# Attention values of half a group in one block every second step, and the last output products in the order in which their banks come free

### Which function is being tuned?

```python
# --- layer 1 (layers 2 and 3 have the same form; 2 without rel_h, rel_w)
qkv = x.reshape(B, S, C) @ qkv_w.T + qkv_b
attn = jnp.einsum('bqc,bkc->bqk', q * scale, k)
attn = (attn.reshape(B * nh, h, w, h, w) + rel_h[:, :, :, :, None] + rel_w[:, :, :, None, :]).reshape(B * nh, S, S)
attn = jax.nn.softmax(attn, axis=-1)
out = jnp.einsum('bqk,bkc->bqc', attn, v)
return out @ proj_w.T + proj_b
...
x = x + _L1_conv_ref(_gn(x), ...)
```

### Which lines change?

`quarter_at` becomes `halves_at`: a half is done whole, both pieces, in step 9+2h (kind 1) or 7+2h (kind 2), and the step after it has none. In the tail of layer 3 the output products of `c` = 2, 3 wait for VectorE's first copy alone and stand ahead of the wait for ScalarE's second copy. The number of instructions and the data they read and write are the same.

```diff
-    def quarter_at(self, s):
+    def halves_at(self, s):
 
-        group, quarter = divmod(s - VALUE_AFTER[self.kind], GROUP)
-        return (2 * group + quarter // 2, quarter % 2) if 0 <= 2 * group < HALVES_OF[self.kind] else (None, None)
+        half, odd = divmod(s - VALUE_AFTER[self.kind], GROUP // 2)
+        return (half,) if odd == 0 and 0 <= half < HALVES_OF[self.kind] else ()
...
                     pe.wait_ge(S["o_dve"], u.at("o_dve", 2 * (PAIRS - 2)))
+                    pe.wait_ge(S["copied_dve"], u.at("copied_dve", 1))
+                    for c in range(2, 4):
+                        own_products(c, range(PAIRS - 2))
                     pe.wait_ge(S["copied"], u.at("copied", 2))
-                    pe.wait_ge(S["copied_dve"], u.at("copied_dve", 1))
-                    for c in range(2, CH):
+                    for c in range(4, CH):
                         own_products(c, range(PAIRS - 2))
...
-                    for half in range(HALVES_OF[2] - 2, HALVES_OF[2]):
-                        for e in range(2):
-                            own_values(half, e)
+                    for s in range(u.tiles - 1, u.tiles + VALUE_AFTER[2]):
+                        for half in u.halves_at(s):
+                            for e in range(2):
+                                own_values(half, e)
...
-                        half, part = u.quarter_at(s)
-                        if half is not None and (kind == 1 or s < u.tiles - 1):
-                            (quarter_values if kind == 1 else own_values)(half, part)
+                        for half in u.halves_at(s) if kind == 1 or s < u.tiles - 1 else ():
+                            for part in range(2):
+                                (quarter_values if kind == 1 else own_values)(half, part)
```

### Where does the old version spend its time?

The page is one execution under the profiler, slowest core; times in us unless marked ns, Lnnn a source line. Parts: engine busy times, 40 slices in busy tenths (PEclk is TensorE's granted clock), DMA queues, the critical chain, the costliest instruction groups (busy, mean ns, idle before and its releaser), DMA issues.

```text
span 1473.4 us, 20452 instructions; the slowest of 8 cores (1468.2 to 1473.4 us)
## 1 busy us (share of the span) xinstructions
PE 1383.8 (94%) x7356; PEld 989.2 (67%) x7356; DVE 950.5 (65%) x1458; ACT 729.0 (49%) x1354; POOL 577.1 (39%) x554
## 2 busy tenths in 40 slices
PE   4999899999999999999899998999999799889998
PEld 3877667876576666665567775666665467778776
DVE  5325586643387777768946538788888945765553
ACT  2347787224864544545512546555555612444442
POOL 1237584221154544444512235455445512333321
PEclk9999999999999999999999999999999999989999
DMA  4510001521047667567774116777777772333533
GB/s 133 139 44 2 1 1 43 175 79 44 22 98 173 157 151 170 137 158 170 167 201 139 44 43 147 172 182 169 175 173 180 174 180 73 87 107 80 122 83 79
DMA packets 61907, 172.10 MB, mean 117 GB/s; under 512 B 16624, under 2 KB 17648, under 8 KB 61680
## 3 DMA queue, kind: packets, MB, share of 16 engines
q1 hardware_dynamic: 58656, 163.20, 45.3%
q10 hardware_dynamic: 3152, 7.61, 1.3%
HBM read 52.51 MB, written 7.08 MB: 40 GB/s over the span
## 4 chain that ended last, share of the span: by engine, by line
PE 75%; DVE 12%; ACT 3%; POOL 3%; issue 3%; DMA 1%; SPq 1%; DVEq 0%; ACTq 0%; POOLq 0%
PE scb L981 10%; PE pvb L925 5%; DVE negmax L1591 5%; PE ptb L925 4%; PE scb L606 4%; PE pjb L606 4%; PE scb L607 4%; PE scb L608 4%; PE scb L860 4%; PE pjb L607 3%; PE pjb L608 3%; PE ptb L606 3%; PE scb L864 3%; PE scb L865 3%; DVE turns L1615 3%
## 5 line engine op out<-in xcount | busy, mean ns | idle before, releaser
L1765 POOL TENSOR_SCALAR probs<-probs,rinv 128x1024 f32<-128x1024 f32 (+2 forms) x312 | 300.6, 965 | 460.0 <-DVE rinv L1596 459.7
L1316 ACT ACTIVATE probs<-scb,negmax 128x1024 f32<-128x1024 f32 (+2 forms) x300 | 281.4, 938 | 317.7 <-DVE negmax L1591 315.4
L1591 DVE TENSOR_REDUCE negmax<-scb 128x1 f32<-128x1024 f32 (+2 forms) x300 | 298.3, 995 | 184.4 <-PE scb L865 86.7
L1716 POOL TENSOR_TENSOR wlow<-wraw,whigh 128x768 fp32r<-128x768 f32 x82 | 153.1, 1868 | 398.6 <-ACT whigh L1128 398.4
L1615 DVE STREAM_TRANSPOSE turns<-probs 128x1024 f32<-128x1024 f32 x212 | 260.1, 1227 | 3.1 <-DMA ring<-turns 1.7
L1128 ACT ACTIVATE whigh<-wraw 128x768 fp32r<-128x768 f32 x82 | 68.9, 840 | 95.6 <-PE scb L981 36.8
L860 PE MATMUL scb<-ma,sa 128*128 128x512 f32 (+2 forms) x248 | 103.5, 417 | 13.2 <-POOL sl L1758 10.8
L606 PE MATMUL scb<-xh,whigh 128*128 128x512 f32 x264 | 106.3, 403 | 4.8 <-DVE xl L1430 4.8
L925 PE MATMUL ptb<-ring,vals 128*64 128x256 f32 x768 | 105.3, 398 | 4.4 <-DMA ring<-turns 4.4
L925 PE MATMUL pvb<-ring,vals 128*64 128x256 f32 x768 | 103.5, 391 | 1.4 <-DMA ring<-turns 1.4
L607 PE MATMUL scb<-xl,whigh 128*128 128x512 f32 x264 | 103.8, 393 | 0.0
(11 more groups left out here) (217 smaller groups left out, 2749.5 us busy)
## 6 DMA issues: line engine op xcount, KB each, us to landing
ring<-turns SPq DMA_DIRECT2D x848, 128.0 KB, 2.4
wraw<-wq_in SPq DMA_DIRECT2D x24, 384.0 KB, 4.2
wraw<-wk_in SPq DMA_DIRECT2D x20, 384.0 KB, 3.2
wraw<-wv_in SPq DMA_DIRECT2D x20, 384.0 KB, 3.4
wraw<-wo_in SPq DMA_DIRECT2D x18, 384.0 KB, 3.7
x_mid<-x ACTq DMA_DIRECT2D x12, 512.0 KB, 5.6
probs<-x_mid SPq DMA_DIRECT2D x12, 512.0 KB, 5.1
x<-xT_in SPq DMA_DIRECT2D x6, 512.0 KB, 9.5
```

The costliest lines, as they stand in the source:

```text
L1316: act.activation(prob_of(kind, g, t), score_of(kind, g, t), ACT.Exp, bias=negmax[:, g % COLS:g % COLS + 1], accum_out=rsum[:, g % COLS:g % ...
L1591: dve.tensor_reduce(negmax[:, g % COLS:g % COLS + 1], score_of(kind, g, t), AX.X, ALU.max, negate=True).then_inc(S["max_done"], 1)
L1716: pool.tensor_tensor(wlow[:, slot], wraw[:, slot], whigh[:, slot].bitcast(F32), ALU.subtract) \
L1765: pool.tensor_scalar(prob, prob, rinv[:, g % COLS:g % COLS + 1], 1.0, ALU.mult, ALU.mult) \
```

### How fast was the old version?

| what | value |
|---|---|
| time, median of 3 runs | 1478.9 us (1568.43, 1478.9, 1475.79) |
| time of the profiled execution | 1475.24 us |
| its span, slowest core (core 4) | 1473.4 us |
| spans of the 8 cores | 1468.2 to 1473.4 us |
| granted TensorE clock, mean of a core | 0.988 to 0.990 |
| TensorE busy | 1383.8 us, 94% |
| VectorE busy | 950.5 us, 65% |
| ScalarE, GpSimd busy | 729.0 us, 577.1 us |
| chain of work that ended last | TensorE 75%, VectorE 12% |

### What did the forecast say?

TensorE was taken as the bound, nearly gapless in all three layers. 12.0 + 7.3 + 4.0 = 23.3 us off 1475.24 gives 1451.9, taken as 1453, or 1454.5 with one stretch at 1.2 GHz; range 1444 to 1463.

### Did it help?

New time over old: 0.984, so faster.

The changed kernel took 1453.36 and 1454.63 us, against 1475.79 to 1478.9 before: a ratio of 0.984, 95% interval 0.981 to 0.987. That is 1.6% less: clear of zero, but inside the 2% that count as no change here. In some executions of most of these kernels the cores of one die or both run at a lower granted clock (the changed kernel then took 1608.59 and 1614.11 us, at 0.81 to 0.83), and such executions and cores are left out unless the text names them. The profiled execution took 1453.36 us, its slowest core 1451.5 against 1473.4 before: 21.9 us of span less, where the sum said 23.3.

What follows compares the result with a forecast made beforehand.

Steps and rivals of the forecast that it cites:

- the sum: Whole kernel: the gains of layers 1, 2 and 3, 12.0 + 7.3 + 4.0, make 23.3 us.
- The price of a border and the count: Value blocks, all three layers: each merge saves 0.35 us; 44 merges each in layers 1 and 2, 8 in layer 3.
- Layer 1, 12.0 us: Layer 1: three filled rounds 9.6 us, the last filled round 2.1, in front of the output products 0.3.
- the first round: Layer 1 to step 16: gain taken as 0, since step 13's values wait for a DMA issued 0.5 us later.
- Layer 2, 7.3 us: Layer 2: three filled rounds of 2.1 us each, 6.3, plus the last filled round and 0.2 at the end.
- The 1.1 us wait of step 11: Layer 2, filled rounds: step 11's score waits 1.1 us for tile 9's exponentials, leaving 2.1 of 3.2 us.
- Layer 3, 4.0 us: Layer 3: seven merges 2.4 us, less 0.86 given back, make 1.6; the tail's new order wins 2.4.
- Nearly every merge counts: All layers: all 33.6 us of merges and the tail's 2.4 arrive, 1439 us or some more; chance 0.17.
- VectorE becomes the bound: Layer 2 and half of layer 1: gains only 0 to 3 and about 6 us, 1463 to 1467 total; chance 0.17.
- The change does not do what it says: Value blocks: the border belongs to the bank or half switch, leaving the tail's 2.4 us, 1473; chance 0.05.
- The slower one: All rounds: gathered TensorE idle time brings 26 stretches at 1.2 GHz, losing 44 us, 1496 total; chance 0.05.
- What would show it: Changed profile: 16-pass blocks with one border, rounds 3.2 and 2.1 us shorter, new `probs` waits, the tail's 2.36 us idle gone.

Runs made afterwards that it cites:

- first_quarters: Changed kernel with the first four halves of layers 1 and 2 (steps 9 to 16) kept in quarters: ratio 0.982, span 1446.7 us.
- the halved transposes: Kernel before and changed kernel, each with VectorE transposing half the columns from tile 8 on in layers 1 and 2: ratios 0.993 and 0.979.
- two_halves: Changed kernel with the values of two halves in one block every fourth step: 1537.3 us.
- two small edits of order: Changed kernel with first four halves of layers 1 and 2 in quarters and ScalarE's weight-block rounding behind the exponentials: ratio 0.980, span 1445.2 us.
- values_only: Changed kernel with the old order of layer 3's tail, values in whole halves: ratio 0.989, span 1454.1 us on core 4.
- half_transposes_before: Kernel before, VectorE transposing only 512 of 1024 columns per tile from tile 8 on in layers 1 and 2: ratio 0.993, span 1465.3 us.

### Why was the prediction right or wrong?

- *The price of a border and the count.* Right: 2.08 us for sixteen passes; 8 x 0.347 us a round where nothing else changes.
- *Layer 1, 12.0 us.* Measured 10.8. Filled rounds 3.1 each, 3.2 predicted; the last filled round 2.4, 2.1 predicted; behind it 1.1, 0.3 predicted, so the unfilled round was not hidden whole. **The step that failed is the first round**, taken as 0 and measured at +2.0. Its wait was forecast exactly (3.0 us), and the stretch at 1.2 GHz was named beside the sum, at 1.5 us. It cost 2.7, and first_quarters shows that it belonged in the sum. The Trainium skill, page "TensorE: Matmul & The Clock Gate", section "HAM oscillation — how this bites in real kernels", has an engine that waits for data between bursts start the next one throttled; at 3 us that was the better guide than the row that showed no stretch at 1.77 us, and the trace agrees on 7 of 8 cores.
- *Layer 2, 7.3 us.* Measured 8.1; rounds 1.84, predicted 2.1. The 1.1 us wait of step 11 came, at 0.77, for the reason given. The wait at the score of step 16 (973.80 before), which was to stay in part, went whole, because a wait of 1.19 us at step 15 stands in front of it. **That second wait is a step the prediction missed**: its cause is ScalarE's queue, which I had not looked at, having followed VectorE alone. The last round and what follows gave 1.5, not 0.2. The first round gave 0.1 back where 0 was predicted, though its DMA wait grew from 2.36 to 3.58 us: the stretch at 1.2 GHz behind it was there before.
- *Layer 3, 4.0 us.* 3.8 up to the first product: the tail's order 2.5 (2.4 predicted), the merges 1.3 (1.6 predicted). The reason for the smaller share of the merges was half right: not only the transposes of tile 22, but ScalarE's first copy and GpSimd's scaling hold the last transposes. 0.8 us more were lost at the start of the layer, where a stretch at 1.2 GHz that both kernels have lasted longer (13.7 us against 10.2 on these cores; 6 of the changed kernel's cores have 13.7, none before). By the medians of the 8 cores the loss is 0.3 us.
- *The rivals.* "Nearly every merge counts" fell to layer 2's waits and the first round. "VectorE becomes the bound" fell for the filled rounds with the halved transposes, which left layer 2's difference at 1.8 us. "The change does not do what it says" fell with the block of sixteen. The slower one did not come here: two long waits grew, from 1.77 to 3.04 us in layer 1 and from 2.36 to 3.58 in layer 2, and only the first of them got a stretch that it did not have. two_halves shows that it is real.
- *What would show it.* Blocks, rounds, the DMA wait, the new `probs` waits were as listed; the tail's 2.36 us went but 1.04 came back in two waits; the granted clock was 0.985.
- *The sum.* 23.3 against 21.9 us. Layer 1 gave 1.2 us less, layer 2 gave 0.8 more, and 0.8 went at layer 3's start and 0.3 ahead of layer 1: misses of both signs, so the total is nearer than its terms by luck.

### What carries over to other kernels?

Putting instructions of one shape together was worth the border that the timeline shows (0.347 us each) where TensorE was never idle; next to a wait it is worth what the wait leaves, so list the waits that each move lengthens, on every engine's queue and not only the busiest one's. Grouping has an optimum: sixteen passes won 1.6%, thirty-two lost 1.5% or more, with 49 us of waiting for the sets and 18 falls of the clock instead of 4. A change of this kind is best followed by looking at each new wait's queue: two small edits of order brought 6.3 us of span more, over a quarter of what the change had won.

### What did the hardware show that was not expected?

How often a wait of TensorE is followed by matmuls at 1.2 GHz depends on its length, and above some 2 us it is likely but never certain: 0 of 48 cores at 1.67 to 1.87 us, 40 of 48 at 2.3 to 2.45, 40 of 48 at 2.9 to 3.2, 45 of 48 at 3.5 to 3.7. A stretch cost up to 2.7 us, as much as eight merges.

A wait of one length can be harmless in one kernel and not in another. The 2.4 us in the tail were followed by full speed on all 8 cores of the kernel before (sixteen products in 3.53 us), by 1.7 us more on all 8 cores of values_only (5.22 us), and on 4 of 8 in half_transposes_before. In values_only two short waits (0.77 and 0.27 us) stand ahead of it; in half_transposes_before none does, so they are not needed for the fall. What decides stays open.
